# Attention weights read from PSUM by VectorE for all 32 tiles of a chunk, and gather indices widened by ScalarE

## The diff under test

ScalarE no longer weights tiles; VectorE weights all four groups of eight. Its weights come from a second copy that VectorE writes into PSUM (`bank[2 + q]`, columns 128 to 255) by a multiply of the same operands as that of `ex`; the values stay in SBUF. The copy in SBUF stays, for ScalarE's `ze`. The cast of the indices goes from GpSimd to ScalarE: chunks 0 and 1 ahead of each pass, and later ones inside the pass. In k = 0 it comes after the `Exp` of the chunk before, in k = 1 and 2 after `ze` is written. The lists of semaphores and the step counts follow.

```diff
-STEPS = {"edges0": 134, "edges1": 36, "edges2": 32}
+STEPS = {"edges0": 134, "edges1": 38, "edges2": 34}
...
-                        pool.tensor_copy(idx[:, q, :], src_i[:, bass.ds(2 * TC * i + q * TC, TC)]).then_inc(idx_ready, 1)
                         pool.wait_ge(idx_ready, gc + 1)
...
+            def widen_indices(c, q):
+
+                nc.scalar.activation(idx[:, q, :], src_i[:, bass.ds(TC * c, TC)], ACT.Copy).then_inc(idx_ready, 1)
...
                     if finish:
                         chunk_tail(prev)
+                        if onward:
+                            widen_indices(c + 1, pq)
...
-                        for j in range(TC - SB, TC):
-                            for h in range(H):
-                                vals = g(q, j, D)[:, F * h:F * h + F]
-                                ins = nc.scalar.activation(vals, vals, ACT.Copy, scale=ex[:, TC * h + j:TC * h + j + 1])
-                        ins.then_inc(rest_weighted, 1)
+                        if not last:
+                            widen_indices(2 * i + (q + 2), q)
...
-                            if s < NSB - 1:
-                                pe.wait_ge(values_weighted, gc * (NSB - 1) + (s + 1 - CH * (NSB - 1)))
-                            else:
-                                pe.wait_ge(rest_weighted, gc + (1 - CH))
+                            pe.wait_ge(values_weighted, gc * NSB + (s + 1 - CH * NSB))
...
-                    v.tensor_tensor(ex[:, :].rearrange("p (h j) -> p h j", h=H), ex_ps.rearrange("p (h j) -> p h j", h=H),
-                                    times[:, bass.ds(2 * TC * i + q * TC, TC)].unsqueeze(1).to_broadcast([P, H, TC]),
-                                    ALU.mult).then_inc(ex_ready, 1)
+                    turned = ex_ps.rearrange("p (h j) -> p h j", h=H)
+                    repeats = times[:, bass.ds(2 * TC * i + q * TC, TC)].unsqueeze(1).to_broadcast([P, H, TC])
+                    v.tensor_tensor(ex[:, :].rearrange("p (h j) -> p h j", h=H), turned, repeats, ALU.mult).then_inc(ex_ready, 1)
+                    step(v.tensor_tensor(bank[2 + q][:, P:2 * P].rearrange("p (h j) -> p h j", h=H), turned, repeats, ALU.mult))
...
                         dve.wait_ge(ex_ready, gc + 1)
-                        for s in range(NSB - 1):
+                        ordered()
+                        for s in range(NSB):
                             vals = gq(q)[:, s * SB:s * SB + SB, 0:D].rearrange("p j (h x) -> p j h x", h=H)
-                            w = ex[:, :].rearrange("p (h j) -> p j h", h=H)[:, s * SB:s * SB + SB, :]
+                            w = bank[2 + q][:, P:2 * P].rearrange("p (h j) -> p j h", h=H)[:, s * SB:s * SB + SB, :]
                             v.tensor_tensor(vals, vals, w.unsqueeze(3).to_broadcast([P, SB, H, F]),
                                             ALU.mult).then_inc(values_weighted, 1)
```

More of the change, by code:

```diff
@@ L216, in graph_kernel @@
         values_weighted = sem("values_weighted")
-        rest_weighted = sem("rest_weighted")
         attr_copied = sem("attr_copied")
@@ L831, in nodes1 @@
                 act.wait_ge(acc_done, NT + ACC_CREDIT)
+                widen_indices(0, 0)
+                widen_indices(1, 1)
                 square(0)
@@ L863, in nodes2 @@
                 halves = [0]
+                act.wait_ge(acc_done, 2 * NT + ACC_CREDIT)
+                widen_indices(0, 0)
+                widen_indices(1, 1)
                 def bias_half(into, bias, n):
@@ L935, in nodes3 @@
                         root_columns(n3, "ln_var", u + 1, p["std"], p["var"], "ln_std")
+            act.wait_ge(setup_dve, SETUP_DONE)
+            widen_indices(0, 0)
+            widen_indices(1, 1)
             nodes0()
```

## The program it belongs to

```python
e = leaky_relu(s_dst[dst] + s_src[src] + a_b, negative_slope=0.2)
m = segment_max(e, dst, num_segments=n)
e_exp = exp(e - m[dst])
denom = segment_sum(e_exp, dst, num_segments=n)
alpha = e_exp / denom[dst]
out = segment_sum(alpha[:, :, None] * key[src], dst, num_segments=n)
```

## The kernel as it stood

| what | value |
|---|---|
| median of the timed runs | 4446.62 us |
| the profiled execution, its own time | 4448.93 us |
| its span in the profile | 4447.1 us |
| busy: TensorE, VectorE, ScalarE, GpSimd | 3160.5, 3025.6, 1928.2, 2556.8 us |
| chain that ended last, share of the gathers (GpSimd, line 609) | 28% |
| pass k = 0, about 220 to 1560 us: GpSimd busy | 784.67 of 1340 us |
| pass k = 1, about 1790 to 2910 us: GpSimd busy | 827.01 of 1120 us |
| pass k = 2, about 3130 to 4260 us: GpSimd busy | 799.37 of 1130 us |
| ScalarE's weighting, line 784 | 357.1 us in 1664 operations, 307 ns each |

### One profiled run, no edit

The page is one execution under the profiler, slowest core; times in us unless marked ns, Lnnn a source line. Parts: engine busy times, 40 slices in busy tenths (PEclk is TensorE's granted clock), DMA queues, the critical chain, the costliest instruction groups (busy, mean ns, idle before and its releaser), DMA issues.

```text
span 4447.1 us, 100664 instructions
## 1 busy us (share of the span) xinstructions
PE 3160.5 (71%) x23111; PEld 2964.3 (67%) x23111; DVE 3025.6 (68%) x10308; ACT 1928.2 (43%) x6256; POOL 2556.8 (57%) x2594
## 2 busy tenths in 40 slices
PE   3677877887787878476676666777766666766767
PEld 2577777887787768476676666764456666666756
DVE  5488888888887884366676676655446666666665
ACT  1455555555555543334344343424334344343334
POOL 2675555555556500477777777720177777777750
PEclk8899899889989986587787877878767877877877
DMA  5655444444554521333333333311122222222221
GB/s 105 167 140 130 128 128 123 129 123 131 134 134 124 129 55 46 79 81 76 80 78 75 82 74 78 80 41 39 43 55 53 54 54 53 54 53 54 54 55 45
DMA packets 770609, 379.80 MB, mean 85 GB/s; under 512 B 426693, under 2 KB 717048, under 8 KB 770312
## 3 DMA queue, kind: packets, MB, share of 16 engines
q1 hardware_dynamic: 690440, 209.01, 20.8%
q0 software_dynamic: 79872, 168.00, 15.3%
HBM read 352.97 MB, written 23.72 MB: 85 GB/s over the span
## 4 chain that ended last, share of the span: by engine, by line
POOL 28%; PE 25%; issue 16%; DVE 16%; ACT 7%; DMA 4%; DVEq 3%; SPq 1%; ACTq 0%; POOLq 0%
POOL gall L609 28%; PE bank L1064 3%; DVE dots L1663 3%; PE bank L1065 3%; ACT ze L713 2%; PE zb L1099 2%; PE zb L1100 2%; PE zb L1101 2%; DVE ze L1654 2%; DVE s_oh L1682 2%; DVE acc L1695 2%; PE bank L1110 2%; PE bank L1111 1%; PE zb L1041 1%; DMA efr<-in_edge_attr_dram 1%
## 5 line engine op out<-in xcount | busy, mean ns | idle before, releaser
L609 POOL DMA_INDIRECT gall<-src_tab,idx x2496 | 2482.2, 994 | 798.7 <-issue 732.7
L1064 PE MATMUL bank<-s_oh,gall 128*128 128x128 f32 x3328 | 744.4, 309 | 193.4 <-ACT ze L777 191.6
L1611 DVE TENSOR_TENSOR acc<-acc,bank 128x256 f32 x1664 | 701.0, 421 | 25.7 <-PE bank L1065 15.4
L1064 PEld LDWEIGHTS bank<-s_oh,gall 128*128 128x128 f32 x3328 | 565.1, 213 | 215.5 <-issue 193.5
L1065 PE MATMUL bank<-s_oh,ze 128*128 128x128 f32 x3328 | 701.3, 296 | 0.0
L1579 DVE TENSOR_SCALAR s_oh<-iota_row,rel 128x128 f32<-128x128 f32 x1664 | 490.7, 298 | 281.0 <-PE bank L1065 221.1
L680 ACT ACTIVATE oht<-bank 128x512 f32<-128x512 f32 x416 | 247.6, 595 | 770.6 <-PE zb L1041 514.3
L1065 PEld LDWEIGHTS bank<-s_oh,ze 128*128 128x128 f32 x3328 | 564.0, 213 | 0.0
L1110 PE MATMUL bank<-s_oh,ze 128*128 128x128 f32 x1664 | 350.2, 294 | 191.5 <-DVE acc L1695 147.2
L1023 PE MATMUL bank<-ident,s_oh 128*128 128x128 f32 x1664 | 448.8, 286 | 12.3 <-DVE s_oh L1579 10.2
L1041 PEld LDWEIGHTS zb<-win,oht 128*128 128x128 f32 x3328 | 416.7, 198 | 28.0 <-DMA win<-dst_tab 24.1
(11 more groups left out here) (273 smaller groups left out, 5603.2 us busy)
## 6 DMA issues: line engine op xcount, KB each, us to landing
win<-dst_tab SPq DMA_DIRECT2D x832, 65.0 KB
efr<-in_edge_attr_dram SPq DMA_DIRECT2D x104, 384.0 KB
gall<-src_tab,idx POOLq DMA_INDIRECT x2496
s_oh<-rel_d SPq DMA_DIRECT2D x104, 256.0 KB, 3.8
win<-dst_tab SPq DMA_DIRECT2D x1664, 2.0 KB
efr<-in_edge_attr_dram SPq DMA_DIRECT2D x104, 192.0 KB
efr<-in_edge_attr_dram SPq DMA_DIRECT2D x103, 128.0 KB
efr<-in_edge_attr_dram SPq DMA_DIRECT2D x103, 64.0 KB
```

The lines of the kernel that those rows point to most:

```text
L609: pool.indirect_dma_start(g(q, j, width), None, src_tab[k], bass.IndirectOffsetOnAxis(idx[:, q, j:j + 1], 0)).then_inc(gather_in[q][j // S ...
L1064: mm(slot[:, 0:P], vals(j), s_oh[:, j, :], start=True, stop=True)
L1611: v.tensor_tensor(win_acc, win_acc, agg_ps(j % AGG_RING).rearrange("p (a n) -> p a n", a=2), ALU.add).then_inc(acc_done, 1)
```

## Measured

The edit saved 2.4% of the run time.

The changed kernel takes 4340.89 us, the median of 4 runs (4336.38 to 4347.77). The kernel before, run beside it, takes 4449.49 us (4437.52 to 4459.05). The ratio is 0.9759, with a 95% interval of 0.9730 to 0.9787: about 108 us less.

What follows compares the result with a forecast made beforehand. GpSimd's gathers were taken to set the pace in k = 1 and 2. Savings of 26 x 3.1 = 81 us and a 6 us charge in k = 0 gave 4446 - 81 + 6, about 4370 us, range 4325 to 4420.

Steps and rivals of the forecast that it cites:

- the mechanism: k = 1 and 2: weighting with all operands in SBUF stretches gathers up to 1.97 us; weights from PSUM should stop it.
- The strongest rival: Any wide VectorE multiply of gathered values stretches gathers, PSUM or not; about 4465 us, with slower given 0.08.
- The cast: GpSimd between chunks, k = 1 and 2: the cast's 0.7 us a chunk should go.
- The saving a chunk in k = 1: Pass k = 1, paced by the gathers: 1.8 us saved a chunk, over 26 chunks.
- the period before: GpSimd before the change: one cast to the next takes 42.0 us, 40.0 of it for 32 undisturbed gathers.
- the gather loop after the change: GpSimd's gathers for a chunk, without stretching and cast: falls to some 40.2 us.
- The saving a chunk in k = 2: Pass k = 2, where the buffer loop asks about 41 us: 1.3 us saved a chunk, over 26 chunks.
- another loop: Buffer refilled only after its chunk is summed: gathers, landing 2.3 us and work, halved; about 41 us in k = 2.
- the 1.0 us by which I let the work on a chunk grow: Attention passes: VectorE's added work, part hidden behind ScalarE's `ze` and TensorE's first tiles; k = 1 grows 36 to 37 us.
- VectorE's extra 1.5: VectorE, each chunk: one more weighting operation of 1.22 us and a second weights copy put at 0.3 us.
- ScalarE's share: ScalarE's weighting in k = 1 and 2 was not on the path, so its removal brings little.
- Pass k = 0: The cast joins ScalarE's chain: 0.25 us a chunk charged, 6 us slower in all, less whatever hides.

## Afterwards

### Why the prediction was right: the gathers set the pace, and VectorE's operands set the gathers

The forecast was 4370 us, in a range of 4325 to 4420, against a time before of 4446.62; measured were 4340.89. The direction and the mechanism held. The gain was larger than forecast, 108 us instead of 76.

**The main cause.** GpSimd's gathers paced both attention passes, and VectorE's weighting stretched them as long as values and weights both lay in SBUF. With the weights read from PSUM, and nothing else of the change made, the kernel took 4384.2 instead of 4452.5 us (ratio 0.984). With the weights read from SBUF again, and all else of the change left in, it took 4427.1 us: 82 of the 108 us were lost. The gathers' share of the chain that ended last was 22% in the changed kernel and 33% in that one. I estimate that some 18 of the 82 go to the fourth weighting operation, which the kernel before didn't have: the gathers of a chunk were stretched by 1.66 us in sum with four operations and by 1.32 with three, over 52 chunks. TensorE's clock does not account for the gain: its mean granted share of full speed is 0.818 before and 0.834 after, but 0.832 in the kernel with the weights back in SBUF.

In the kernel with the weights back in SBUF gathers beside the weighting took 1.97 us; in the changed kernel, beside the same four operations of the same 1.2 us, they took 0.94. The Trainium skill, page "SBUF — State Buffer", section "Who interferes with whom", says that a VectorE instruction with two inputs in SBUF contends with a GpSimd instruction that reads SBUF. This case agrees: the gather reads its indices from SBUF, and it went from 0.94 to 1.97 us. The page puts that down to a read port that the two engines share; the runs here show the dependence on where the operand lies, not the port.

**The strongest rival.** I had said that any wide multiply of the gathered values might stretch the gathers, PSUM or not. It fell: in the changed kernel 183 gathers began during such an operation, and each took 0.94 to 0.96 us. Its price, about 4465 us, doesn't follow from the terms that I gave: a cast that is cancelled and 6 us in k = 0 leave 4452 us. The kernel in which four operations did stretch the gathers, with the cast gone, took 4427.1 us.

**The cast.** I said that the cast held GpSimd up by 0.7 us a chunk and that this would go. It did: the gap between the gathers of two chunks was 0.71 us wider with the cast than without. With only the cast put back on GpSimd the kernel took 4391.1 us, about 43 us more than the changed one; some 35 of them lie in the two attention passes.

**The saving a chunk in k = 1: forecast 1.8 us, measured 2.1.** The part of the span with this pass fell by 54.3 us, over 26 chunks. Two terms of the sum were a little off. I took the period before from a single chunk, 42.0 us, but from the first gather of the first chunk to that of the last, 25 chunks on, the pass averages 42.3 (1834.5 to 2892.8 us). And I put the gather loop after the change at 40.2 us: over the 832 gathers of this pass one comes every 1.252 us, so 32 make 40.1.

**The saving a chunk in k = 2: forecast 1.3 us, measured 1.55.** I said that another loop takes over there: gathers of a chunk, their landing, the work on it, and only then the refill of its buffer. It does: at 10 of its 25 chunk boundaries GpSimd now waits 0.9 to 1.4 us, where 0.3 is usual, for the last sum into `acc`; in k = 1 no such gap is above 0.5 us. The size was off by half a microsecond. I put that loop at about 41 us; over this pass one gather comes every 1.265 us, so 32 take 40.5. My 1.3 does not even follow from that loop: its terms, (40.2 + 2.3 + 40) / 2, give 41.25 us, a saving of 0.8, so that 1.3 lay near the measured value by luck. The term that was too large is the 1.0 us by which I let the work on a chunk grow, in both passes, for VectorE's extra 1.5. From the start of the weights' copy into `ex` to the first sum into `acc`, in the median of the 26 chunks, k = 1 went from 5.03 to 6.36 us, 1.3 longer, which the slack of that pass took up. In k = 2 it stayed at 5.92 us: there ScalarE's `ze`, twice as wide at up to 3.6 us, holds TensorE back for longer than the added work lasts. Without the charge the same loop gives (40.2 + 2.3 + 39) / 2 = 40.8 us.

**ScalarE's share.** I said that its 32 operations a chunk were off the path. With them put back, and VectorE weighting three groups, the kernel took 4346.4 us, the same ratio of 0.976. So taking 340 us of work from ScalarE brought nothing once VectorE had the eight tiles to weight instead; what the freed ScalarE would bring with nothing added to VectorE was not run.

**Pass k = 0: forecast 6 us slower, and it was not.** I charged the cast to ScalarE's chain at 0.25 us a chunk. The part of the span up to the second clearing of `acc` is 1796, 1802 and 1805 us in the three profiled kernels in which ScalarE casts, and 1810, 1811 and 1820 in the three in which GpSimd does, so some 13 us shorter in the mean, with one profile of each. This is the step that had the wrong sign. Why the pass gets shorter is open: the later cast also shifts the gathers to a later time in the chunk (GpSimd waits 15.7 us for ScalarE's cast at 844.58 us), and no run here changed the timing alone.

### What to carry to other kernels

When GpSimd's DMA issue paces a stage, compare the length of its quick instances with that of its slow ones, and see which VectorE operation runs beside the slow ones: moving one operand of that operation to PSUM was worth 73 us here at a cost of 0.2 us a chunk. Put the small work that sits between two batches of gathers, such as a cast of 0.22 us, on an idle engine, since what it costs is its whole gap of 0.7 us. And do not count busy time that a change takes away: 340 us less on ScalarE, for 65 more on VectorE, gave nothing here.

### What the runs showed of the hardware

A gather met by the weighting of 1.22 us took 1.97 us instead of 0.94, and two such gathers came in a row beside four weighting operations: summed, 1.32 us a chunk for three operations and 1.66 for four. The gather waits for one operation at a time: 137 of 141 gathers that began during a weighting operation ended 0.81 to 0.94 us after the end of that operation. VectorE lost almost nothing at the same time: its longest weighting operation took 1.28 us in the kernel before, against a median of 1.218. VectorE's multiply was no slower with its broadcast operand in PSUM (1.214 us). And 32 ScalarE operations beside the gathers, on values and weights in SBUF, left them at 0.94 to 0.95 us.
